# Writing the f16 high half of the feed-forward's squares straight from ScalarE's Square, with all f32 squares on GpSimd and new loop orders

### What is the reference?

```python
h = _bitlinear(x, w_fc) + gate * (x @ v.T @ fast_b.T @ u.T)   # hidden 1024, rank 16
r = jnp.maximum(h, 0.0)
return _bitlinear(r * r, w_proj)
```

### What does the change do?

ScalarE's Square reads the f32 relu and writes HI in f16 directly, for all eight j (`sq_hi`); its four in-place f32 squares are gone. GpSimd makes the f32 square of all eight j in place, after `sq_hi` has read the buffer; VectorE's `sq_lo` waits for that square. The two semaphores of the squares become one. The step lists of the loop's body are ordered anew on four engines. Lines of the lists that the argument doesn't use are left out.

```diff
 PE_STEPS = steps("""
-    scores.0 scores.1 l0_xT.0 scores.2 l0_xT.1 l0_xT.2 l0_proj.0 l0_xT.3 scores.3 l0_proj.1 scores.4 pv.0 scores.5
-    pv.1 scores.6 wo.0 pv.2 pv.3 scores.7 pv.4 wo.1 pv.5 l0_out.0 l0_out.1 l0_out.2 wo.2 pv.6 f1_xT.0 pv.7 f1_xT.1
-    wo.3 low.0 l0_out.3 f0_xT.0 fc.0 f1_xT.2 fc.1 f1_xT.3 fc.2 low.1 fc.3 f0_xT.1 f0_out.0 fc.4 fc.5 f0_out.1
-    f0_xT.2 fc.6 f0_xT.3 fc.7 f0_out.2 proj.0 f0_out.3 a_xT.0 proj.1 proj.2 a_xT.1 proj.3 a_xT.2 a_xT.3 G.0 G.1 V.0
-    V.1
+    scores.0 scores.1 l0_xT.0 scores.2 l0_xT.1 scores.3 l0_xT.2 l0_proj.0 l0_xT.3 scores.4 l0_proj.1 pv.0 scores.5
+    pv.1 scores.6 pv.2 wo.0 scores.7 pv.3 pv.4 wo.1 pv.5 l0_out.0 l0_out.1 l0_out.2 l0_out.3 wo.2 pv.6 pv.7 f1_xT.0
+    f1_xT.1 wo.3 f0_xT.0 low.0 f1_xT.2 fc.0 fc.1 f0_out.0 f1_xT.3 fc.2 f0_xT.1 low.1 fc.3 fc.4 f0_out.1 f0_xT.2 fc.5
+    fc.6 f0_xT.3 fc.7 f0_out.2 f0_out.3 a_xT.0 proj.0 proj.1 proj.2 a_xT.1 proj.3 a_xT.2 a_xT.3 G.0 G.1 V.0 V.1
...
 ACT_STEPS = steps("""
...
-    f1_xT.1 l0_norm_y.1 wo.3 low.0 l0_out.3 f0_xT.0 a_norm_y.3 l0_norm_y.2 fc.0 f1_xT.2 sq.0 fc.1 f1_xT.3 sq_hi.0
-    fc.2 l0_norm_y.3 low.1 sq.2 sq_hi.1 fc.3 f0_xT.1 f0_out.0 sq_hi.2 fc.4 sq_hi.3 fc.5 f0_out.1 sq.4 sq_hi.4
-    f0_xT.2 fc.6 f0_norm_y.0 f0_norm_y.1 f0_xT.3 sq_hi.5 f0_out.2 fc.7 sq.6 sq_hi.6 f0_out.3 sq_hi.7 a_xT.0
-    f0_norm_y.2 f0_norm_y.3 a_xT.1 a_xT.2 a_xT.3 f1_norm_y.0 f1_norm_y.1 G.0 f1_norm_y.2 G.1 V.0 V.1 f1_norm_y.3
...
+    f1_xT.0 l0_norm_y.1 f1_xT.1 wo.3 low.0 l0_norm_y.2 a_norm_y.3 l0_norm_y.3 f0_xT.0 f1_xT.2 fc.0 sq_hi.0 fc.1
+    sq_hi.1 f0_out.0 f1_xT.3 fc.2 sq_hi.2 low.1 fc.3 sq_hi.3 f0_xT.1 f0_norm_y.0 fc.4 f0_xT.2 sq_hi.4 f0_out.1 fc.5
+    sq_hi.5 fc.6 f0_xT.3 f0_norm_y.1 f0_out.2 sq_hi.6 fc.7 sq_hi.7 f0_out.3 a_xT.0 f0_norm_y.2 f0_norm_y.3 a_xT.1
+    a_xT.2 a_xT.3 f1_norm_y.0 f1_norm_y.1 G.0 G.1 f1_norm_y.2 V.0 V.1 f1_norm_y.3
...
 DVE_STEPS = steps("""
...
-    f0_stat.1 f1_stat.3 l0_ystat.3 f1_norm.3 f0_xT.0 f1_xT.2 f1_xT.3 f0_stat.2 sq_lo.0 f0_norm.1 low.1 f0_norm.2
-    sq_lo.1 f0_stat.3 f0_xT.1 f0_ystat.0 sq_lo.2 sq_lo.3 f0_norm.3 f0_ystat.1 f0_xT.2 sq_lo.4 a_stat.0 f0_xT.3
-    sq_lo.5 a_norm.0 f0_ystat.2 proj.0 a_stat.1 sq_lo.6 sq_lo.7 f0_ystat.3 proj.1 a_norm.1 f1_ystat.0 a_xT.0
-    a_stat.2 a_stat.3 a_xT.1 a_norm.2 a_norm.3 f1_ystat.1 a_xT.2 a_xT.3 proj.2 f1_ystat.2 proj.3 G.0 f1_ystat.3 G.1
...
+    f0_stat.1 f0_xT.0 f1_stat.3 f1_xT.2 f0_norm.1 f1_norm.3 f0_stat.2 sq_lo.0 f1_xT.3 f0_ystat.0 f0_norm.2 low.1
+    sq_lo.1 sq_lo.2 f0_xT.1 f0_stat.3 sq_lo.3 f0_xT.2 f0_norm.3 f0_ystat.1 a_stat.0 sq_lo.4 f0_xT.3 sq_lo.5 a_norm.0
+    a_stat.1 f0_ystat.2 f0_ystat.3 proj.0 sq_lo.6 sq_lo.7 f1_ystat.0 proj.1 a_norm.1 f1_ystat.1 a_xT.0 a_stat.2
+    a_stat.3 a_xT.1 a_norm.2 a_norm.3 proj.2 a_xT.2 a_xT.3 f1_ystat.2 proj.3 f1_ystat.3 G.0 G.1 V.0 V.1
...
 POOL_STEPS = steps("""
...
-    a_ystat.2 f1_stat.1 l0_ystat.1 a_add.2 f0_stat.0 l0_add.1 f1_stat.2 a_ystat.3 l0_ystat.2 a_add.3 l0_add.2
-    f1_stat.3 l0_ystat.3 sq.1 f0_stat.1 f0_stat.2 l0_add.3 sq.3 f0_stat.3 sq.5 f0_ystat.0 f0_ystat.1 f0_add.0
-    f0_add.1 a_stat.0 sq.7 f0_ystat.2 a_stat.1 f0_ystat.3 f0_add.2 f0_add.3 a_stat.2 a_stat.3 f1_ystat.0 f1_ystat.1
-    f1_add.0 f1_add.1 f1_ystat.2 f1_ystat.3 f1_add.2 f1_add.3
...
+    f1_stat.0 a_ystat.2 f1_stat.1 f0_stat.0 a_add.2 l0_ystat.2 l0_add.1 f1_stat.2 l0_ystat.3 a_ystat.3 l0_add.2
+    a_add.3 l0_add.3 f0_stat.1 f1_stat.3 sq.0 f0_stat.2 sq.1 sq.2 f0_ystat.0 sq.3 f0_stat.3 f0_add.0 sq.4 f0_ystat.1
+    sq.5 a_stat.0 f0_add.1 sq.6 sq.7 a_stat.1 f0_ystat.2 f0_ystat.3 f0_add.2 f0_add.3 a_stat.2 a_stat.3 f1_ystat.0
+    f1_ystat.1 f1_add.0 f1_ystat.2 f1_add.1 f1_ystat.3 f1_add.2 f1_add.3
...
-        sq_ready, r2_hi, t_hi, t_step = [sem("sq_ready0"), sem("sq_ready1")], sem("r2_hi"), sem("t_hi"), sem("t_step")
+        sq_ready, r2_hi, t_hi, t_step = sem("sq_ready"), sem("r2_hi"), sem("t_hi"), sem("t_step")
...
                         last = act.activation(rl(j)[:, i * 512:(i + 1) * 512], S_bank(s)[:, i, :], ACT.Relu,
                                               scale=sc_rl[:, f:f + 1])
                     last.then_inc(S_free[S_USE[s] % 2], 1)
-                if step == "sq":
-
+                if step == "sq_hi":
                     wait_read(act, b, S_free, NS, S_USE[("fc", j)])
-                    act.activation(rl(j), rl(j), ACT.Square).then_inc(sq_ready[j % 2], 1)
-                if step == "sq_hi":
-                    act.wait_ge(sq_ready[j % 2], b * 4 + j // 2 + 1)
-
-                    act.activation(hidden(HI, j), squares(j), ACT.Copy).then_inc(r2_hi, 1)
+                    act.activation(hidden(HI, j), squares(j), ACT.Square).then_inc(r2_hi, 1)
...
                 if step == "f1_norm":
                     norm(b, "f1", xn_b, xb, j)
                 if step == "sq_lo":
-                    dve.wait_ge(r2_hi, b * 8 + j + 1)
+                    dve.wait_ge(sq_ready, b * 8 + j + 1)
                     dve.tensor_tensor(hidden(LO, j), squares(j), hidden(HI, j), ALU.subtract).then_inc(r2_ready, 1)
                 if step == "proj":
                     use = T_USE[s]
@@ -1379,9 +1372,8 @@
                     rstd(b, step[:-6] + "y", j)
                 if step == "sq":
 
-                    wait_read(pool, b, S_free, NS, S_USE[("fc", j)])
-                    pool.tensor_tensor(rl(j), rl(j), rl(j), ALU.mult) \
-                        .then_inc(sq_ready[j % 2], 1)
+                    pool.wait_ge(r2_hi, b * 8 + j + 1)
+                    pool.tensor_tensor(rl(j), rl(j), rl(j), ALU.mult).then_inc(sq_ready, 1)
                 if step == "a_add":
 
                     if j % 2 == 0:
```

More of the change, by code:

```diff
@@ L55 @@
 ACT_STEPS = steps("""
-    scores.0 ph.0 l0_xT.0 l0_xT.1 l0_xT.2 scores.1 ph.1 l0_xT.3 l0_proj.0 scores.2 l0_proj.1 ph.2 scores.3 abs.0
-    ph.3 pv.0 exp.0 ln.0 scores.4 ph.4 dA.0 pv.1 ct.0 wo.0 scores.5 ph.5 pv.2 pv.3 a_norm_y.0 scores.6 ph.6 pv.4
-    scores.7 wo.1 ph.7 pv.5 l0_out.0 a_norm_y.1 l0_norm_y.0 l0_out.1 wo.2 pv.6 l0_out.2 f1_xT.0 a_norm_y.2 pv.7
-    f1_xT.1 l0_norm_y.1 wo.3 low.0 l0_out.3 f0_xT.0 a_norm_y.3 l0_norm_y.2 fc.0 f1_xT.2 sq.0 fc.1 f1_xT.3 sq_hi.0
-    fc.2 l0_norm_y.3 low.1 sq.2 sq_hi.1 fc.3 f0_xT.1 f0_out.0 sq_hi.2 fc.4 sq_hi.3 fc.5 f0_out.1 sq.4 sq_hi.4
-    f0_xT.2 fc.6 f0_norm_y.0 f0_norm_y.1 f0_xT.3 sq_hi.5 f0_out.2 fc.7 sq.6 sq_hi.6 f0_out.3 sq_hi.7 a_xT.0
-    f0_norm_y.2 f0_norm_y.3 a_xT.1 a_xT.2 a_xT.3 f1_norm_y.0 f1_norm_y.1 G.0 f1_norm_y.2 G.1 V.0 V.1 f1_norm_y.3
+    scores.0 l0_xT.0 ph.0 scores.1 ph.1 l0_xT.1 l0_xT.2 scores.2 l0_xT.3 l0_proj.0 ph.2 scores.3 l0_proj.1 abs.0
+    ph.3 exp.0 ln.0 scores.4 pv.0 ph.4 ct.0 pv.1 dA.0 scores.5 pv.2 scores.6 wo.0 ph.5 ph.6 pv.3 a_norm_y.0 pv.4
+    scores.7 wo.1 ph.7 l0_out.0 pv.5 l0_out.1 a_norm_y.1 l0_norm_y.0 l0_out.2 l0_out.3 wo.2 pv.6 a_norm_y.2 pv.7
+    f1_xT.0 l0_norm_y.1 f1_xT.1 wo.3 low.0 l0_norm_y.2 a_norm_y.3 l0_norm_y.3 f0_xT.0 f1_xT.2 fc.0 sq_hi.0 fc.1
+    sq_hi.1 f0_out.0 f1_xT.3 fc.2 sq_hi.2 low.1 fc.3 sq_hi.3 f0_xT.1 f0_norm_y.0 fc.4 f0_xT.2 sq_hi.4 f0_out.1 fc.5
+    sq_hi.5 fc.6 f0_xT.3 f0_norm_y.1 f0_out.2 sq_hi.6 fc.7 sq_hi.7 f0_out.3 a_xT.0 f0_norm_y.2 f0_norm_y.3 a_xT.1
+    a_xT.2 a_xT.3 f1_norm_y.0 f1_norm_y.1 G.0 G.1 f1_norm_y.2 V.0 V.1 f1_norm_y.3
 """)
@@ L73 @@
 DVE_STEPS = steps("""
[L74 to L78, removed]
-    f0_stat.1 f1_stat.3 l0_ystat.3 f1_norm.3 f0_xT.0 f1_xT.2 f1_xT.3 f0_stat.2 sq_lo.0 f0_norm.1 low.1 f0_norm.2
-    sq_lo.1 f0_stat.3 f0_xT.1 f0_ystat.0 sq_lo.2 sq_lo.3 f0_norm.3 f0_ystat.1 f0_xT.2 sq_lo.4 a_stat.0 f0_xT.3
-    sq_lo.5 a_norm.0 f0_ystat.2 proj.0 a_stat.1 sq_lo.6 sq_lo.7 f0_ystat.3 proj.1 a_norm.1 f1_ystat.0 a_xT.0
-    a_stat.2 a_stat.3 a_xT.1 a_norm.2 a_norm.3 f1_ystat.1 a_xT.2 a_xT.3 proj.2 f1_ystat.2 proj.3 G.0 f1_ystat.3 G.1
-    V.0 V.1
+    l0_stat.0 scores.0 l0_stat.1 l0_norm.0 l0_stat.2 scores.1 l0_xT.0 l0_norm.1 l0_norm.2 l0_stat.3 pl.0 l0_xT.1
+    scores.2 l0_xT.2 l0_norm.3 rinv.0 pl.1 l0_xT.3 scores.3 pl.2 scores.4 rinv.1 pl.3 scores.5 delta.0 rinv.2 cum.0
+    pv.0 rinv.3 pl.4 scores.6 rinv.4 pv.1 num.0 rden.0 pv.2 z.0 a_ystat.0 pl.5 s.0 w.0 pv.3 rinv.5 rinv.6 scores.7
+    pv.4 pl.6 rinv.7 xs.0 a_ystat.1 pl.7 l0_ystat.0 l0_ystat.1 pv.5 f1_stat.0 l0_ystat.2 a_ystat.2 f1_stat.1 pv.6
+    f0_stat.0 f1_norm.0 f1_norm.1 pv.7 l0_ystat.3 f1_xT.0 f0_norm.0 f1_stat.2 f1_xT.1 a_ystat.3 f1_norm.2 low.0
+    f0_stat.1 f0_xT.0 f1_stat.3 f1_xT.2 f0_norm.1 f1_norm.3 f0_stat.2 sq_lo.0 f1_xT.3 f0_ystat.0 f0_norm.2 low.1
+    sq_lo.1 sq_lo.2 f0_xT.1 f0_stat.3 sq_lo.3 f0_xT.2 f0_norm.3 f0_ystat.1 a_stat.0 sq_lo.4 f0_xT.3 sq_lo.5 a_norm.0
+    a_stat.1 f0_ystat.2 f0_ystat.3 proj.0 sq_lo.6 sq_lo.7 f1_ystat.0 proj.1 a_norm.1 f1_ystat.1 a_xT.0 a_stat.2
+    a_stat.3 a_xT.1 a_norm.2 a_norm.3 proj.2 a_xT.2 a_xT.3 f1_ystat.2 proj.3 f1_ystat.3 G.0 G.1 V.0 V.1
 """)
@@ L90 @@
 POOL_STEPS = steps("""
-    l0_stat.0 l0_stat.1 l0_stat.2 l0_stat.3 den.0 a_ystat.0 a_add.0 a_ystat.1 l0_ystat.0 f1_stat.0 l0_add.0 a_add.1
```

(9 more changed lines are left out.)

### What did one profiled run look like?

One profiled execution on the slowest core, in us unless ns is written; L12 is line 12 of the kernel. 1 busy time (PEld: TensorE's weight loads), 2 busy tenths in 40 slices (PEclk: granted clock), 3 DMA queues, 4 the chain that ended last, 5 costly groups with the idle time before them and its releaser, 6 DMA issues.

```text
span 604.7 us, 9797 instructions
## 1 busy us (share of the span) xinstructions
PE 494.0 (82%) x3216; PEld 336.1 (56%) x3216; DVE 462.2 (76%) x1222; ACT 381.4 (63%) x611; POOL 291.1 (48%) x490
## 2 busy tenths in 40 slices
PE   3825453889988998899979988899889989997894
PEld 3524332545774576556755675457745765685463
DVE  7638678387988978688987796879888786657663
ACT  4773254259667984488668855596679845564772
POOL 3513188020259788311387875302597882025336
PEclk9855567799999999999998999999999999999998
DMA  7300001006530002135510002165300001643001
GB/s 217 102 1 2 0 1 46 25 1 106 105 69 2 2 2 105 40 69 80 109 23 0 1 28 80 38 109 102 69 2 1 1 35 45 121 85 63 2 2 69
DMA packets 75290, 29.63 MB, mean 49 GB/s; under 512 B 69458, under 2 KB 71908, under 8 KB 75236
## 3 DMA queue, kind: packets, MB, share of 16 engines
q1 hardware_dynamic: 75236, 28.93, 21.5%
HBM read 7.95 MB, written 4.19 MB: 20 GB/s over the span
## 4 chain that ended last, share of the span: by engine, by line
DVE 30%; PE 26%; POOL 19%; issue 12%; ACT 9%; SPq 1%; DMA 1%; POOLq 0%; ACTq 0%; DVEq 0%
PE ps_S L591 15%; PE ps_T L591 6%; DVE xn_f L1162 4%; DVE nmax L1258 3%; DVE r L1283 3%; POOL xf L1357 2%; POOL rs_f0y L1346 2%; POOL rs_f L1346 2%; PE ps_F L591 2%; ACT pr L896 2%; DVE xn_b L1162 2%; DVE pre L1192 2%; POOL xn_b L1328 1%; DMA r<-in_L_ffn_w_fc 1%; DVE st_l L1150 1%
## 5 line engine op out<-in xcount | busy, mean ns | idle before, releaser
L591 PE MATMUL ps_T<-vv,pT 128*128 128x256 f16 x768 | 88.5, 273 | 7.8 <-DVE on L1269 7.7
L591 PE MATMUL ps_S<-xT_a,gT 128*128 128x512 f16 x384 | 87.4, 379 | 5.6 <-issue 3.3
L591 PEld LDWEIGHTS ps_T<-vv,pT 128*128 128x128 f16 x768 | 74.4, 98 | 21.0 <-DVE on L1269 9.5
L591 PE MATMUL ps_S<-xT_b,t_fc 128*128 128x512 f16 x256 | 67.3, 385 | 7.2 <-DVE tT L1254 7.2
L591 PEld LDWEIGHTS ps_S<-xT_a,gT 128*128 128x128 f16 x384 | 36.5, 98 | 48.8 <-ACT pr L896 5.1
L599 PE MATMUL ps_F<-ident,xn_f 128*128 128x128 f32 x192 | 32.8, 302 | 37.4 <-DVE xn_f L1162 37.4
L591 PE MATMUL ps_T<-t_pr,r 128*128 128x256 f16 x512 | 58.1, 273 | 1.6 <-DVE r L1283 1.6
L591 PEld LDWEIGHTS ps_T<-t_pr,r 128*128 128x128 f16 x512 | 49.8, 98 | 8.4 <-DVE r L1283 2.5
L896 ACT ACTIVATE pr<-ps_S,nmax,c_qk 128x1024 f32<-128x1024 f32 x32 | 38.4, 1201 | 22.1 <-DVE nmax L1261 21.7
L599 PEld LDWEIGHTS ps_F<-ident,xn_f 128*128 128x128 f32 x192 | 24.0, 154 | 47.0 <-issue 39.1
L1243 DVE TENSOR_TENSOR ph<-pr,ph 128x1024 f16<-128x1024 f32 x32 | 38.7, 1210 | 8.2 <-ACT ph L903 8.1
(11 more groups left out here) (262 smaller groups left out, 1241.9 us busy)
## 6 DMA issues: line engine op xcount, KB each, us to landing
xin<-in_L_attn_x SPq DMA_DIRECT2D x8, 512.0 KB, 3.7
out<-xb SPq DMA_DIRECT2D x16, 256.0 KB, 2.3
r<-in_L_ffn_w_fc SPq DMA_DIRECT2D x1, 1024.0 KB, 7.9
r<-in_L_ffn_w_proj SPq DMA_DIRECT2D x1, 1024.0 KB, 6.3
pT<-ph SPq DMA_TRANSPOSE x32, 4.3
ph<-in_L_ffn_W SPq DMA_DIRECT2D x1, 256.0 KB
xb<-in_L_attn_wq SPq DMA_DIRECT2D x1, 256.0 KB, 2.9
xb<-in_L_attn_wk SPq DMA_DIRECT2D x1, 256.0 KB, 3.3
```

The costliest lines, as they stand in the source:

```text
L591: last = pe.matmul(dst, lhsT, rhs, start=(n == 0), stop=(n == len(terms) - 1))
```

### How fast was the old version?

| | before |
|---|---|
| median time | 607.4 us |
| the profiled execution's own time | 606.48 us |
| its span | 604.7 us |
| granted TensorE clock, mean share of full | 0.937 |
| TensorE matmul busy | 494.0 us (82%) |
| VectorE busy | 462.2 us (76%) |
| ScalarE busy | 381.4 us (63%) |
| GpSimd busy | 291.1 us (48%) |
| chain that ended last: VectorE / TensorE / GpSimd / issue / ScalarE | 30 / 26 / 19 / 12 / 9% |

### What did the forecast say?

The prediction took TensorE as the feed-forward's limit, busy 45.38 of 48.00 us. A net gain of 1 us of its idle time per batch, 4 us in four batches, gave 603 us, with a range of 593 to 614 us.

### What happened to the run time?

The kernel now needs 6.3% more time.

The kernel takes 645.7 us (median of 4 runs, 645.5 to 646.6) where the kernel before takes 607.4 us: the ratio is 1.063, with a 95% interval of 1.061 to 1.066. It is 38 us slower, outside the predicted range.

The account below looks back on a forecast made before the run.

Parts of the forecast that it names:

- TensorE bounds the feed-forward: First relu to last a_xT: TensorE busy 45.38 of 48.00 us, so at most about 2.6 us a batch can be won.
- ScalarE is relieved of 4.2 us a batch: Feed-forward: four in-place squares of 1.06 us leave ScalarE per batch, taking it from 35.7 to about 31.5 busy us.
- GpSimd pays out of idle time: Feed-forward: four more squares, 8.7 us a batch, fit GpSimd's idle time, 5.8 us of it waiting for relus; busy 46.8 of 48.
- That a busier GpSimd leaves VectorE alone: Feed-forward: unstated assumption; the forecast counts no slowdown of VectorE from GpSimd's four added squares a batch.
- The new lists shorten the way by putting both last f0_out ahead of proj: Before proj: both last f0_out steps ahead should shorten ScalarE's 5.0 us wait for GpSimd's f0y scales.
- The rival, GpSimd nearly full, 615 us: GpSimd's in-order squares delay f0y scales and adds before the next batch's G, 2 us a batch; slower overall had 0.33.
- The lists outside the feed-forward: Outside the feed-forward: the reordered lists can move the time either way; no size given.

### Why was the prediction wrong?

The main cause is two costs of about equal size, which overlap: four more f32 squares a batch on GpSimd, and the new step lists. With HI from ScalarE's Square and all eight f32 squares on GpSimd, but the old lists, the kernel took 628.9 us (+22 us). With the new lists, but the four even f32 squares back on ScalarE, it took 631.9 us (+25 us). Together they are the changed kernel's 645.7 us (+38 us). Both runs hold HI from Square; without the four squares the old lists took 611.5 us with it, so some 4 us may stand in both.

- **TensorE bounds the feed-forward: right before the change, no longer behind it.** From the first relu to VectorE's start on proj.0 it was busy 29.3 of 30.6 us. After, it is idle for 7 of 38.6 us and GpSimd is busy for 35.05. The prediction took TensorE's idle 2.6 us as the most that could be won, but set no such bound on what could be lost.
- **ScalarE is relieved of 4.2 us a batch: nearly right in size, of no use.** Its busy time fell by 3.7 us a batch, from 381.4 to 366.7 us, and the kernel got slower.
- **GpSimd pays out of idle time: the step that failed for the squares.** The prediction set 8.7 us of squares against 5.8 us of waiting and 48 us of stage. But the squares all fall into the 30.6 us up to VectorE's start on proj.0, where GpSimd had 22.85 us already; 22.85 and 8.7 are 31.5, more than there is. That excess alone is 1 us a batch; what was lost is more. With the four even squares' GpSimd work replaced by one product of 128x2, in the old lists, the division took 611.5 us, so the squares cost 17.4 of its 22 us. With three powers of 128x2 of about the same GpSimd time in their place it took 621.7 us: 10.1 us are lost with the powers too, to the filled queue and to what VectorE holds them up, and 7.2 us go with the data of the squares.
- **That a busier GpSimd leaves VectorE alone: a term put at nothing without a reason, and wrong.** Beside the squares VectorE's busy time rose from 462.2 to 483.5 us in the old lists, with the same instructions; with the powers it was 465.0 us. A pair of norms took 3.89 us instead of 0.73. The trace of the kernel before shows such a pair at 2.39 us beside a square (start, us, engine, line, instruction):

```profile
348.52 2.39 DVE L1162 TENSOR_SCALAR xn_f<-xf,mv_a,rs_a 128x256 f32<-128x256 f32 x2
```

```profile
348.87 1.89 POOL L1383 TENSOR_TENSOR pr<-pr 128x1024 f32<-128x1024 f32 x1 [0.85 <-ACT pr L932]
```

- **The new lists shorten the way by putting both last f0_out ahead of proj: the step that failed for the lists.** Only f0_out.3 moved; f0_out.2 stood ahead of proj.0 before. The wait of ScalarE for the f0y scales was 5.9 us instead of 5.0. With f0_out.3 the lists also put a_xT.0 ahead of proj.0; it waits for the front's norm, behind GpSimd, and proj.0, whose four low halves were done, waited with it. Proj.0 alone put back ahead of both took 636.5 us, so its place cost 9 us. In the batch looked at it was 4.1 us of idle TensorE, and then 2.2 us of matmuls at half clock; not all of that came back in each batch.
- **The rival, GpSimd nearly full, 615 us: right in kind, too small, and mostly on another path.** It put 2 us a batch on the way to the next batch's G. The new division of the squares in the old lists cost 5.6 us a batch (22.3 us over four batches), and most of it stands ahead of proj.0: 36.7 instead of 30.7 us from the first relu in three batches, and at most 1 us more from there to the copy of G. The rival's 615 us also lay outside the range of 593 to 614 us, although 0.33 was put on slower.
- **The lists outside the feed-forward "can move it either way":** they lengthened the attention stretch by 3.1 to 4.3 us in the first three batches, of which some 1.9 us in the batch looked at is work put there. Moving ScalarE's f16 copy of the sixth probability tile, and then also VectorE's low half of it, ahead gave 646.0 and 648.9 us; the rest is not located.

### What carries over to other kernels?

Set added work against the idle time of the very stretch in which it must be done, not against that of a longer window: GpSimd had 10 us free in 48 and not 8.7 in the 30.6 that counted. In an engine's fixed list, a step that waits for a long chain in front of steps that are ready makes both late: here proj.0's place cost 9 us. An engine whose own work is unchanged can still slow down beside a neighbour, so look in the trace before for the times of its instructions beside the neighbour's (2.39 us for a pair of norms instead of 0.73), and add up busy times of engines that the change does not touch.

### What did the runs show of the hardware?

Large GpSimd instructions and VectorE hold each other up. In the old lists with eight squares on GpSimd, one of VectorE's low halves (two inputs in SBUF) took 2.92 us instead of 1.22 and a pair of f32 norms 3.89 instead of 0.73 us, while GpSimd's 32 squares took 2.30 us on average instead of an undisturbed 1.89, and one of them 4.12 us beside a pair of norms and a low half that took their 0.72 and 1.21 us. In the changed kernel a GpSimd power of only 128x2 took 3.32 us instead of 0.70, among VectorE's low halves:

```profile
349.28 3.32 POOL L1339 TENSOR_TENSOR rs_f0y<-ve_f0y,half_neg 128x2 f32<-128x2 f32 x1
```

The Trainium skill, "GPSIMD Engine Reference", section Specifications, says that GpSimd shares its SBUF interfaces with VectorE, with contention for VectorE instructions that have two SBUF inputs or run in a mode with two ports. The low half, which has two SBUF inputs, agrees with its 2.92 us, and with the 4.12 us of the square beside another one and the norms. Over the whole run the norms lost more than the low halves: in the changed kernel those on xn_f with mv_f and mv_a took 41.8 us instead of 28.9, and all low halves 43.6 instead of 39.7. In which mode the norms run no run here shows.

In the changed kernel the granted clock was 0.50 for the four microseconds that followed 4.1 us of idle TensorE, 0.83 over the next four of busy TensorE, and 1.00 over the four behind those. Three proj steps took 12.65 us there, where three at the full clock take 10.5.
